# Cross attention of a decoder layer: the band mask joined to the row maximum on VectorE, and the next batch's input transposes spread over the last two head pairs

## What was changed

The mask was added to the scores by one more matmul per head, of an identity and a bf16 tile `far`. Now `far` is a float32 tile with three blocks (mask, zeros, mask), of which a row block takes two, and four VectorE instructions per pair (one for each head and row block) read scores and mask, write the negated masked scores into `probs`, and leave the row's minimum of them in `negmax`. ScalarE's exponential reads `probs` with scale -1 where it read PSUM, and the next pair's scores wait for `max_ready` in place of `exp_done`. VectorE's wait for the scores becomes an instruction of its own (`stand`). The copy `low_o` has one buffer in place of two. Of the four `nx` steps the first moves from pair 7 to the end of pair 6, and in pair 7 the other three alternate with `y`, `V` and `y`.

```diff
     steps = [("S", m)] if m else []
-    steps += [("prj", m + 1)] if m + 1 < PAIRS else [("nx", 0), ("nx", 1)]
+    if m == PAIRS - 1:
+        return steps + [("y", m - 3), ("nx", 1), ("V", m - 1), ("nx", 2), ("y", m - 2), ("nx", 3), ("T", m, 0), ("T", m, 1)]
+    steps += [("prj", m + 1)]
     steps += [("V", m - 1)] if m else []
-    steps += {1: [("v", 1)], 2: [("v", 3)], 3: [("xt", 0)], 4: [("xt", 1)], PAIRS - 1: [("nx", 2), ("nx", 3)]}.get(m, [])
+    steps += {1: [("v", 1)], 2: [("v", 3)], 3: [("xt", 0)], 4: [("xt", 1)]}.get(m, [])
     steps += [("y", m - 3)] if m >= 3 else []
-    steps += [("y", m - 2)] if m == PAIRS - 1 else []
+    steps += [("nx", 0)] if m == PAIRS - 2 else []
     return steps + [("T", m, 0), ("T", m, 1)]
...
     steps = [("S", m)] if m else []
-    steps += [("prj", m + 1)] if m + 1 < PAIRS else [("nx", 0), ("nx", 1)]
+    steps += [("prj", m + 1)] if m + 1 < PAIRS else [("nx", 1)]
     steps += [("V", m - 1)] if m else []
-    steps += {1: [("v", 1)], 2: [("v", 3)], 3: [("xt", 0)], 4: [("xt", 1)], PAIRS - 1: [("nx", 2), ("nx", 3)]}.get(m, [])
+    steps += {1: [("v", 1)], 2: [("v", 3)], 3: [("xt", 0)], 4: [("xt", 1)], PAIRS - 2: [("nx", 0)], PAIRS - 1: [("nx", 2), ("nx", 3)]}.get(m, [])
     return steps + [("T", m, 0), ("T", m, 1)] + ([("outhi", m - 1)] if m else [])
...
     steps = [("S", m), ("T", m - 1, 1)] if m else []
-    steps += [("prj", m + 1)] if m + 1 < PAIRS else [("nx", 0), ("nx", 1)]
+    steps += [("prj", m + 1)] if m + 1 < PAIRS else [("nx", 1)]
     steps += [("V", m - 1)] if m else []
-    steps += {1: [("v", 1), ("norm", 0)], 2: [("v", 3)], 3: [("xt", 0)], 4: [("xt", 1)], PAIRS - 1: [("nx", 2), ("nx", 3)]}.get(m, [])
+    steps += {1: [("v", 1), ("norm", 0)], 2: [("v", 3)], 3: [("xt", 0)], 4: [("xt", 1)], PAIRS - 2: [("nx", 0)],
+              PAIRS - 1: [("nx", 2), ("nx", 3)]}.get(m, [])
     return steps + [("T", m, 0)]
...
         ident = sb("c_ident", [P, P])
-        identb = sb("c_identb", [P, P], BF16)
...
-        far = sb("c_far", [P, T, P], BF16)
...
+        far = sb("c_far", [P, 3, P])
         half = sb("c_half", [P, T])
...
             def _(pool):
-                for m in (ident[:, :], identb[:, :], far[:, 0, :], far[:, 1, :]):
+                for m in (ident[:, :], far[:, :, :]):
                     last = pool.memset(m, 0.0)
...
                 pool.wait_ge(made, 1)
-                for m in (ident, identb):
-                    pool.affine_select(m[:, :], m[:, :], [[-1, P]], ALU.not_equal, 1.0, base=0, channel_multiplier=1)
...
-                pool.affine_select(far[:, 0, :], far[:, 0, :], [[-1, P]], ALU.is_ge, MASKED, base=0, channel_multiplier=1)
-                pool.affine_select(far[:, 1, :], far[:, 1, :], [[1, P]], ALU.is_ge, MASKED, base=0, channel_multiplier=-1)
+                pool.affine_select(ident[:, :], ident[:, :], [[-1, P]], ALU.not_equal, 1.0, base=0, channel_multiplier=1)
...
+                pool.affine_select(far[:, 2, :], far[:, 2, :], [[-1, P]], ALU.is_ge, MASKED, base=0, channel_multiplier=1)
+                pool.affine_select(far[:, 0, :], far[:, 0, :], [[1, P]], ALU.is_ge, MASKED, base=0, channel_multiplier=-1)
...
         pTl = [sb(f"c_pTl{j}", [P, T, L], F32R) for j in range(2)]
-        low_o = [sb(f"c_low_o{i}", [P, L]) for i in range(2)]
+        low_o = sb("c_low_o", [P, L])
         o = [sb(f"c_o{i}", [P, L]) for i in range(2)]
...
                             for t in range(T):
-                                last = act.activation(probs[j][:, t, :], S_ps[j][:, t * L:(t + 1) * L], ACT.Exp,
+                                last = act.activation(probs[j][:, t, :], probs[j][:, t, :], ACT.Exp, scale=-1.0,
                                                       bias=negmax[:, j, t:t + 1], accum_out=sums[:, j, t:t + 1])
...
-                        act.wait_ge(s["r_dve"], ring.freed(("V", i - 2)) if i > 1 else ring.base + RBANKS2)
+                        act.wait_ge(s["r_dve"], ring.freed(("V", i - 1)) if i else ring.base + RBANKS2)
                         for j in range(2):
-                            last = act.activation(low_o[i % 2][high_rows[j], :], ps[high_rows[1 - j], j * L:(j + 1) * L], ACT.Copy)
+                            last = act.activation(low_o[high_rows[j], :], ps[high_rows[1 - j], j * L:(j + 1) * L], ACT.Copy)
                         last.then_inc(s["low_ready"], 1)
...
                     if kind in ("S", "nS"):
-                        dve.wait_ge(s["s_ready"], pair_count(b, step))
+                        stand(dve, s["s_ready"], pair_count(b, step), s["stood"])
                         for j in range(2):
-                            dve.tensor_reduce(negmax[:, j, :], S_ps[j][:, :].rearrange("p (t l) -> p t l", t=T),
-                                              AX.X, ALU.max, negate=True).then_inc(s["max_ready"], 1)
+                            for t in range(T):
+                                last = dve.tensor_tensor_reduce(probs[j][:, t, :], S_ps[j][:, t * L:(t + 1) * L],
+                                                                far[:, 1 - t:3 - t, :].rearrange("p n k -> p (n k)"), -1.0, -MASKED,
+                                                                ALU.add, ALU.min, negmax[:, j, t:t + 1])
+                            last.then_inc(s["max_ready"], 1)
                     elif kind == "T":
...
                             h = high_rows[j]
-                            last = dve.tensor_tensor(o[i % 2][h, :], ps[h, j * L:(j + 1) * L], low_o[i % 2][h, :], ALU.add)
+                            last = dve.tensor_tensor(o[i % 2][h, :], ps[h, j * L:(j + 1) * L], low_o[h, :], ALU.add)
                         last.then_inc(s["r_dve"], 1)
...
                         if not (first and kind == "nS"):
-                            pe.wait_ge(s["exp_done"], 2 * n)
+                            pe.wait_ge(s["max_ready"], 2 * n)
                         pe.wait_ge(s["r_dve"], ring.freed(made_by(step)) if made_by(step) in ring.place else ring.base + RBANKS2)
...
                                     h = slice(j * D2, (j + 1) * D2)
-                                    pe.matmul(S_ps[j][:, t * L:(t + 1) * L], a[h, 0, q], c[h, 1, :], start=t == 0 and n3 == 0, stop=False)
-                        for j in range(2):
-                            last = pe.matmul(S_ps[j][:, L - P:L + P], identb[:, :], far[:, :, :], start=False, stop=True)
+                                    last = pe.matmul(S_ps[j][:, t * L:(t + 1) * L], a[h, 0, q], c[h, 1, :], start=t == 0 and n3 == 0,
+                                                     stop=t == 1 and n3 == 2)
                         last.then_inc(s["s_ready"], 1)
```

## The computation

```python
def _L0_xattn_ref(query, key, value, Wq, Wk, Wv, Wo):
    ...
    local_mask = jnp.abs(idx[:, None] - idx[None, :]) > WINDOW      # WINDOW = 128
    scores = jnp.einsum('bhqd,bhkd->bhqk', q, k) / jnp.sqrt(jnp.float32(HEAD_DIM))
    scores = jnp.where(local_mask, -jnp.inf, scores)
    attn = jax.nn.softmax(scores, axis=-1)
    out = jnp.einsum('bhqk,bhkd->bhqd', attn, v)
    out = out.transpose(0, 2, 1, 3).reshape(Bq, Sq, EMBED)
    return out @ Wo
...
x = _layernorm(x + _L0_xattn_ref(x, ctx_1024, ctx_1024, Wq, Wk, Wv, Wo), axis=-1)
```

## Where the time went without the edit

| | |
|---|---|
| time, median of 3 | 3625.39 us (3622.73 to 3627.3) |
| the profiled execution's own time, and its span | 3627.64 us, 3626.1 us |
| TensorE matmul, busy over the span | 3439.2 us (95%) |
| VectorE, ScalarE, GpSimd, busy over the span | 1780.4 us (49%), 1560.1 us (43%), 1246.0 us (34%) |
| stretch of 50 us in cross attention, from 1500 us: TensorE, VectorE, ScalarE, GpSimd | 49.46, 28.40, 25.77, 19.04 us |
| granted TensorE clock in that stretch | 1.00 of full speed |

### Its profile

One profiled execution on the slowest core, in us unless ns is written; L12 is line 12 of the kernel. 1 busy time (PEld: TensorE's weight loads), 2 busy tenths in 40 slices (PEclk: granted clock), 3 DMA queues, 4 the chain that ended last, 5 costly groups with the idle time before them and its releaser, 6 DMA issues. The chain is left out here.

```text
span 3626.1 us, 70543 instructions
## 1 busy us (share of the span) xinstructions
PE 3439.2 (95%) x24247; PEld 3051.9 (84%) x24247; DVE 1780.4 (49%) x3006; ACT 1560.1 (43%) x3695; POOL 1246.0 (34%) x1751
## 2 busy tenths in 40 slices
PE   6999999995999999999999959999999999999998
PEld 5888888884888888888888859989998988988987
DVE  5676666765555555555555542332224343334241
ACT  2444444443555555555555542332224343334331
POOL 3545555552344444444444411121112121111111
PEclk8999999996999999999999979999999999999999
DMA  2010000003100110010100031321113332224221
GB/s 83 24 35 29 23 35 35 35 29 126 38 35 31 38 40 29 35 40 29 40 29 35 30 127 53 110 86 52 52 52 139 109 139 93 102 90 144 98 98 44
DMA packets 97818, 225.77 MB, mean 62 GB/s; under 512 B 7792, under 2 KB 8048, under 8 KB 97776
## 3 DMA queue, kind: packets, MB, share of 16 engines
q1 hardware_dynamic: 83952, 174.89, 13.5%
q0 software_dynamic: 13824, 50.34, 3.9%
HBM read 165.40 MB, written 59.80 MB: 62 GB/s over the span
## 5 line engine op out<-in xcount | busy, mean ns | idle before, releaser
L48 PE MATMUL e_H<-e_xh,e_w1h 128*128 128x256 f32 x2048 | 582.7, 285 | 25.4 <-DVE e_xl L1662 13.0
L1574 ACT ACTIVATE e_hf<-e_H,e_b1cur 128x256 f32<-128x256 f32 x512 | 214.5, 471 | 907.1 <-PE e_H L50 906.5
L50 PE MATMUL e_H<-e_xh,e_w1l 128*128 128x256 f32 x2048 | 582.4, 284 | 0.0
L49 PE MATMUL e_H<-e_xl,e_w1h 128*128 128x256 f32 x2048 | 582.3, 284 | 0.0
L1637 DVE TENSOR_TENSOR e_hl<-e_hf,e_hh 128x512 fp32r<-128x512 f32 x256 | 165.8, 689 | 838.3 <-ACT e_hh L1580 838.3
L48 PEld LDWEIGHTS e_H<-e_xh,e_w1h 128*128 128x128 f32 x2048 | 395.7, 193 | 33.3 <-issue 15.9
L48 PE MATMUL e_Y<-e_w2h,e_hh 128*128 128x512 f32 x1024 | 401.0, 392 | 2.9 <-DVE e_hl L1637 2.4
L49 PE MATMUL e_Y<-e_w2l,e_hh 128*128 128x512 f32 x1024 | 400.5, 391 | 0.0
L49 PEld LDWEIGHTS e_H<-e_xl,e_w1h 128*128 128x128 f32 x2048 | 395.7, 193 | 4.7
L50 PE MATMUL e_Y<-e_w2h,e_hl 128*128 128x512 f32 x1024 | 398.8, 389 | 0.0
L50 PEld LDWEIGHTS e_H<-e_xh,e_w1l 128*128 128x128 f32 x2048 | 395.6, 193 | 0.0
(11 more groups left out here) (219 smaller groups left out, 8544.3 us busy)
## 6 DMA issues: line engine op xcount, KB each, us to landing
e_raw<-in_L_ffn_W_dram SPq DMA_DIRECT2D x64, 1024.0 KB, 7.3
e_xraw<-x2T SPq DMA_DIRECT2D x32, 512.0 KB, 3.2
e_acc<-x POOLq DMA_DIRECT2D x32, 512.0 KB, 4.2
x<-e_acc POOLq DMA_DIRECT2D x32, 512.0 KB, 3.1
out_dram<-e_res POOLq DMA_DIRECT2D x32, 512.0 KB, 3.2
a_xs<-in_x_dram SPq DMA_DIRECT2D x17, 512.0 KB, 3.2
x<-c_acc SPq DMA_DIRECT2D x17, 512.0 KB, 2.8
x2T<-c_outT SPq DMA_DIRECT2D x17, 512.0 KB, 2.9
```

The lines of the kernel that those rows point to most:

```text
L48: pe.matmul(out, sh, mh, start=first, stop=False)
L49: pe.matmul(out, sh, ml, start=False, stop=False)
L50: return pe.matmul(out, sl, mh, start=False, stop=last)
L1574: last = act.activation(hf[j][:, a, :], H_ps[2 * (c % 2) + j][:, a * L:(a + 1) * L], ACT.Gelu, bias=b1cur[:, FT * c + 2 * j + a:FT * c + 2 ...
```

## Measured

Change in run time: -0.83%.

| | before | after |
|---|---|---|
| time, median | 3625.40 us | 3593.89 us (3593.38 to 3594.34) |
| ratio of times, 95% interval | | 0.9917 (0.9903 to 0.9931) |
| profiled execution, span | 3626.1 us | 3591.8 us |
| one batch of the cross attention in the trace (from the first score matmul of one batch to that of the next) | 75.13 us | 72.99 us |

31.5 us less. The interval reaches from 25 to 35 us, because executions of the kernel before lie up to 10 us apart. All batches but the first and the last have the same length within 0.05 us, in both traces. The first 15 batches together are 32.2 us shorter, 2.15 us each; the last, which has no next inputs to transpose, is 0.2 us shorter.

A forecast was written before the change was run, and what follows sets the result against it. TensorE, busy about 49 of 50 us in cross attention, was taken to bound the stage. Savings of 31 (mask), 4 (stretched matmul) and 8 (transposes), less 7 (later probabilities), gave 36 us: 3589 us, range 3572 to 3609.

The forecast's parts named there:

- The input transposes: Cross attention: spreading them removes most of their wait for the banks, 12 us in 16 batches, of which 8 us counted.
- The mask matmuls: TensorE, between a pair's scores and the next projection: removing two per pair saves 0.24 us, 31 us over 128 pairs.
- the stretched matmul behind: First projection matmul after the mask, 0.47 us: up to 10 us more may go with the mask, 4 us counted.
- What VectorE takes back: Cross attention: later maxima delay probabilities about 0.2 us; three pairs charged 0.15 us in 16 batches, 7 us lost.
- The four instructions: VectorE, per pair: four instructions of 256 columns replace two reductions of 685 ns, 1.69 us in place of 1.37 us.
- The way to a slower kernel: VectorE: accumulator reads (203 ns) make its step 2.5 us; 64 us lost over 128 pairs, about 3646 us; slower: chance 0.08.
- A longer wait of the value product: Within the slower case: low parts for the value product come 1.1 us later, some 0.5 us lost per pair.

## Review

### Why the prediction was right, and where its sum was not

**The outcome.** Forecast were 3589 us, 3572 to 3609; it took 3593.89 us. Direction, range and nearly the size were right, but two terms were wrong by a factor of about two, in opposite directions, and made up for each other. That the sum came within 5 us is in part luck.

**The main cause** is the new order of the input transposes. Put into the kernel before by itself it takes the time from 3624.4 to 3604.7 us, 19.7 us less. The mask on VectorE takes another 10.8 us off (3604.7 to 3593.9 us), and only on top of the new order: put in by itself it gives nothing (3624.5 us). The two make 30.5 us; the 31.5 us of the result are set against other runs of the kernel before, 1 us longer.

**The input transposes** were counted at 8 us, from the wait that names them, 8.0 us in some 11 batches; their new order gave 19.7 us. That was the step that failed: about half of what the new order frees stood under another name. In the last pair only two short transposes (0.79 us) lay between the scores and the value product of the pair before, so this product waited for VectorE, which makes the maxima of the new scores first. It took 1.93 us, and 1.04 us with the new order alone, where an output product covers the wait. The input transposes fell from 2.61 to 1.58 us. Of these 1.9 us per batch 0.8 us went into new waits in the same pair: now its transposes of probabilities wait for GpSimd, and the next batch's projection waits for the low parts of the last input transposes (from the first transpose of probabilities to that projection it became 1.58 us from 0.79). Pair 6, which took over one of the input transposes, won 0.2 us back.

**The mask matmuls** were counted at 35 us: 0.24 us per pair, read as all beyond the usual 0.12 us between the last score matmul and the next product, and 4 us for the stretched matmul behind. With the mask matmuls taken out and nothing put in, 0.21 of the 0.36 us remain, and the matmul behind is stretched a little more, not less (0.22 us to the next one, 0.20 us before). So this gap stands between scores and projection with or without a mask, and the mask cost 0.15 us of TensorE per pair, 0.13 us with the matmul behind it, 17 us in all. Taking the mask away altogether saved 18 us under the new order (3604.7 to 3586.6 us) and 24.8 us under the old one, where the earlier maxima shorten waits as well.

**What VectorE takes back** was counted at 7 us and is 7.3 us under the new order (3593.9 against 3586.6 us with no mask). The prediction had the mechanism right, pairs whose transposes wait for the division. It had the parts wrong. It charged three pairs 0.15 us; the traces show 0.32 us in the transposes of one pair and 0.09 us in the value product of the last pair's list. The four instructions take 1.46 us against 1.29 us, not 1.69 against 1.37 us, since they overlap; the rest of the 0.32 us is a later start on VectorE (0.16 us) and slower exponentials (0.07 us). In pairs 5 and 6 the way from the first scores to the second head's division is 5.97 us before and 5.97 to 5.98 us after: where this chain ends last, moving the mask from one engine to the other brings nothing.

**The way to a slower kernel** that the prediction named, an accumulator read behind each new instruction, exists: 83 ns each. It costs little, as it overlaps: the four instructions with their reads take 1.46 us, not the 2.5 us that were feared. A longer wait of the value product, which the prediction foresaw from it, came about in small, and only with the old order: there the product takes 2.12 us in place of 1.93 with the mask on VectorE, and in five of 15 batches TensorE's granted clock falls to half for a while, 1.58 us each. That the longer wait brings the fall about is not shown. In these runs the mask paid only once the order was changed.

### What to carry to other kernels

To price instructions that are to go, leave them out of a run or look up the same seam without them: the distance between their neighbours also holds what the seam costs anyway. When a step is moved, count the waits of all steps that it stood in front of, not only its own. And where two changes act on one chain, time each by itself: here one gave 19.7 us, the other nothing, both together 30.5 us against the same runs of the kernel before.

### What was not expected of the hardware

- With the mask on VectorE and the old order, TensorE fell to half clock in five of 15 batches, behind two waits of 0.82 and 0.84 us that begin 2 us apart, at 1.58 us each; with 0.63 and 0.80 us at the same place, before the change, it fell in none. The other ten batches have the same waits and kept the clock, and that the longer waits are the cause is read from the place and not shown by a run of its own.
- The minimum with mask, 421 ns for 128x256 from PSUM with an 83 ns read behind it, repeats every 0.35 us: four of them take 1.46 us, and two reductions of 128x512 without a mask took 1.29 us.
- A matmul of 128 rows starts 0.21 us after one of 64 rows where 0.12 us is usual, and the next again 0.22 us later. Without mask matmuls this seam costs 0.19 us in every pair that goes on to a projection. The first 0.09 us goes with the change of rows; most of the second 0.10 us also stands where the rows stay the same (0.20 us behind the mask matmul). Whether it can be avoided was not tried.
